# Attention: first passes of two units moved among the last projections, and last output rows through two banks

## The chip, the cores and the metric

One core of a Trainium2 chip runs the whole program. A NeuronCore has a matrix engine (TensorE, PE in the profile), three engines that work on rows of data (VectorE or DVE, ScalarE or ACT, GpSimd or POOL), a queue engine that here only issues DMAs (SyncE, SP), and 16 DMA engines. Each engine takes its instructions in the order in which they are written; semaphores order them against the other engines. Matrix products land in PSUM, which has eight banks per partition. The metric is the device time in microseconds: the median of 3 runs.

## The reference

A tower of four layers works on activations of 4 batches of 512 tokens of 256 channels. Each layer has a token or attention part and a feed-forward part, with layer norms between. The change touches the four softmax attentions in it, all of 16 heads of 16 channels. The first of them:

```python
q = (x @ wq).reshape(B, S, N_HEADS, HEAD_DIM).transpose(0, 2, 1, 3)
k = (x @ wk).reshape(B, S, N_KV_HEADS, HEAD_DIM).transpose(0, 2, 1, 3)
v = (x @ wv).reshape(B, S, N_KV_HEADS, HEAD_DIM).transpose(0, 2, 1, 3)
q = q * cos + _rotate_half(q) * sin
k = k * cos + _rotate_half(k) * sin
...
scores = jnp.einsum('bhqd,bhkd->bhqk', q, k) / jnp.sqrt(jnp.float32(HEAD_DIM))
causal = jnp.tril(jnp.ones((S, S), dtype=bool))
scores = jnp.where(causal, scores, -jnp.inf)
attn = jax.nn.softmax(scores, axis=-1)
out = jnp.einsum('bhqk,bhkd->bhqd', attn, v)
return out.transpose(0, 2, 1, 3).reshape(B, S, D) @ wo
```

The second is causal without the rotation, the third has neither mask nor rotation and has biases, the fourth is as the first. Below they are A0, A1, A2 and A3.

## The kernel before

All four are built by `stage_attention` (lines 821 to 1408). A stage has three parts.

*Projections.* For each of the 4 batches `project(b)` makes four tiles (queries and keys, two halves of the heads each; with the rotation each tile is two products, on a pair of banks `pj`) and then the values in `vb`. For tile k, with rotation, VectorE multiplies the two products by cosines and sines and adds them (`combine`, L1337 to L1344, giving F); without it ScalarE copies the product to F (L1275). Then F is split into three bf16 parts: ScalarE writes the high part (`high`, L1283), VectorE subtracts it (`leave`, L1352), ScalarE writes the middle part (L1287), GpSimd the low part (L1073). VectorE's `leave(k - 1)` stands behind `combine(k)`. SyncE writes the parts of each tile to DRAM (`store`, L985) and reads them back as the operands QS and KS of a unit (`load`, six DMAs, L945 and L948).

*Units.* A unit is a batch and a group of four heads, 16 in all. Its first pass (`first_pass`, L1094 and L1098) makes the scores in steps of one bank each, 11 steps with the causal mask and 16 without, and VectorE reduces each step to row maxima (`maxima`, L1307). GpSimd splits the maxima (`split`), TensorE transposes them (`turn_maxima`, L1131), ScalarE copies them (`take_maxima`), and SyncE moves them into QS (L955), so that the second pass (L1111) makes scores less the maximum. ScalarE takes exponentials, and TensorE weighs the values (`weigh`). The first passes of unit u + 2 are made during unit u. Those of units 0 and 1 stand between the projections and unit 0, in the loop ahead of `units(pe, turn)`; I call the stretch from the last tile to the second pass of unit 0 the head. On SyncE the loads of unit 2 stand between the last store and the maxima of unit 0.

*Output rows.* `out_rows(n)` (L1185) makes row block n on one bank `yp`; ScalarE copies it (L1265). Blocks 8 to 15 stand behind the last unit. Block 12 waits for the last scaling (L1069).

The banks: `at` 0 to 3 for first passes and projections, `bt` 0 and 1 for second passes and values, `pv` for the weighing, `my` for the transposed maxima and `yp`. The order is the order in which the code is written; no scheduler moves anything.

## Time and profile before

| what | value |
|---|---|
| median of 3 runs | 4466.15 us (4462.15 to 4476.09) |
| the profiled execution's own time | 4471.32 us |
| its span | 4469.3 us |
| PE busy | 3573.0 us, 80% |
| DVE busy | 2434.9 us, 54% |
| ACT busy | 1358.8 us, 30% |
| POOL busy | 1330.0 us, 30% |
| mean granted TensorE clock | 0.889 of full speed |

The profile is of one execution. Busy shares are means over all stages, so a stage has to be read from the timeline of each engine. A row of a timeline shows when a group of instructions starts, in microseconds from the span's start, how long it lasts, the engine, the line of the kernel and the operation, what it writes and reads, how many instructions it groups (x4), and in square brackets how long the engine was idle before it and what ended that wait. The granted clock, PEclk, is 1.00 at 2.4 GHz and 0.50 at 1.2 GHz. SPq is SyncE's queue: a row is the issue of a DMA, not its transfer.

### The profile page before, as it was taken

Reading aid. Unit: us, or ns where it says so; the run is one execution under the profiler, and the core shown is the slowest. Engines: PE = TensorE matmul, PEld = TensorE weight load, DVE = VectorE, ACT = ScalarE, POOL = GpSimd, SP = SyncE. Lnnn points to the kernel's source line nnn. Section 1 sums busy time; section 2 is a strip of 40 time slices with the busy share of each in tenths; the row PEclk is TensorE's granted clock in tenths of the full one; section 3 lists DMA queues with packets and bytes.
Section 4 is the critical chain, followed back from the end, with each engine's and each line's share of the span. In section 5 each row is a group of like instructions: output and inputs, shape, how many; then the busy total and the mean of one; then the engine's idle time right before and its main releaser. Section 6 shows DMA issues by size and latency. Waiting matters only on the chain. (4 is left out here: it accounts for less than half of the span.)

```text
span 4469.3 us, 53446 instructions
## 1 busy us (share of the span) xinstructions
PE 3573.0 (80%) x15202; PEld 2110.2 (47%) x15203; DVE 2434.9 (54%) x6744; ACT 1358.8 (30%) x3064; POOL 1330.0 (30%) x2223
## 2 busy tenths in 40 slices
PE   7788888888789789998697596788599579488767
PEld 5255555555644445555344264322244345266545
DVE  0599999999267611112476223587577411377232
ACT  2333333333225411111354111465335312211222
POOL 0288888888221200000212102111122110276000
PEclk9788888888889989999799698799799889799879
DMA  2323333232033110000331501321132120100000
GB/s 95 100 65 73 76 76 71 64 75 57 10 108 91 37 43 21 21 0 2 111 90 39 181 28 35 99 72 45 34 110 89 57 107 21 39 0 1 21 21 19
DMA packets 124155, 257.38 MB, mean 58 GB/s; under 512 B 18195, under 2 KB 82069, under 8 KB 119317
## 3 DMA queue, kind: packets, MB, share of 16 engines
q1 hardware_dynamic: 102980, 216.96, 17.7%
q10 hardware_dynamic: 17874, 29.40, 1.8%
q0 software_dynamic: 3072, 8.39, 0.6%
q8 instruction: 91, 1.49, 0.1%
q14 instruction: 138, 1.13, 0.1%
HBM read 211.19 MB, written 42.73 MB: 57 GB/s over the span
## 5 line engine op out<-in xcount | busy, mean ns | idle before, releaser
L1307 DVE TENSOR_REDUCE at_MX<-at_at 128x1 f32<-128x512 f32 (+3 forms) x784 | 466.6, 648 | 170.1 <-PE at_at L1098 120.1
L1248 ACT ACTIVATE at_EX<-at_bt 128x512 f32<-128x512 f32 (+1 forms) x784 | 424.6, 571 | 343.2 <-PE at_bt L1119 230.8
L597 PEld LDWEIGHTS cell_so<-cell_SQ,cell_ident 128*128 128x128 f32 x2048 | 428.2, 221 | 136.5 <-issue 111.5
L609 PE MATMUL cell_kb<-KN,cell_sel 128*128 128x512 f32 x512 | 345.2, 763 | 182.4 <-DVE cell_T L640 177.6
L597 PE MATMUL cell_so<-cell_SQ,cell_ident 128*128 128x128 f32 x2048 | 479.3, 396 | 5.5 <-POOL cell_SQ L709 5.5
L687 ACT ACTIVATE cell_S<-cell_T 128x128 f32<-128x128 f32 x1024 | 284.3, 278 | 643.9 <-DVE cell_T L647 641.5
L718 POOL TENSOR_TENSOR cell_BS<-cell_S,BT 128x128 f32<-128x128 f32 x1024 | 415.8, 406 | 178.2 <-ACT cell_S L687 117.7
L1573 PE MATMUL ex_first<-XT,ex_w 128*128 x896 | 406.5, 597 | 24.4 <-DMA ex_w<-in_e_w 14.4
L219 POOL TENSOR_TENSOR Y<-H,Y 128x1024 f32<-128x1024 f32 x33 | 87.1, 2667 | 962.5 <-POOLq L1539 827.5
L1111 PE MATMUL at_bt<-at_QS,at_KS 99*128 99x512 bf16 (+3 forms) x1024 | 289.1, 330 | 68.9 <-ACT at_EX L1248 59.9
L1094 PE MATMUL at_at<-at_KS,at_QS 96*128 96x512 bf16 (+3 forms) x1024 | 287.3, 336 | 35.3 <-DVE at_V L1358 16.2
L647 DVE TENSOR_TENSOR cell_T<-cell_BS,cell_T 128x128 f32<-128x128 f32 x1024 | 298.0, 291 | 23.8 <-POOL cell_BS L718 5.9
L635 DVE TENSOR_REDUCE cell_DL<-cell_T 128x4 f32<-128x132 f32 x1024 | 294.3, 287 | 17.8
L640 DVE TENSOR_TENSOR cell_T<-cell_DL,cell_kb 128x128 f32<-128x128 f32 x1024 | 296.3, 289 | 0.0
L627 DVE TENSOR_TENSOR cell_T<-cell_S,cell_kb 128x128 f32<-128x128 f32 x1024 | 286.0, 279 | 3.2 <-PE cell_kb L609 3.0
L1633 DVE TENSOR_TENSOR ex_HT<-ex_GA,ex_first 128x512 f32<-128x512 f32 x96 | 66.0, 688 | 378.0 <-ACT ex_GA L1608 378.0
L1573 PEld LDWEIGHTS ex_first<-XT,ex_w 128*128 128x128 f32 x896 | 171.7, 192 | 195.6 <-issue 190.1
L1331 DVE RECIPROCAL at_F<-at_F 128x512 f32<-128x512 f32 x64 | 213.6, 3342 | 78.0 <-DMA at_F<-share 78.0
L609 PEld LDWEIGHTS cell_kb<-KN,cell_sel 128*128 128x128 f32 x512 | 95.8, 225 | 310.3 <-DVE cell_T L640 291.6
L1583 PE MATMUL ex_yp<-ex_w,ex_HT 128*128 128x256 f32 x1024 | 239.0, 379 | 2.0 <-ACT ex_HT L1614 2.0
L1111 PEld LDWEIGHTS at_bt<-at_QS,at_KS 99*128 99x128 bf16 x1024 | 83.6, 97 | 320.3 <-ACT at_EX L1248 282.0
L1583 PEld LDWEIGHTS ex_yp<-ex_w,ex_HT 128*128 128x128 f32 x1024 | 193.7, 190 | 76.4 <-issue 55.0
(343 smaller groups left out, 5587.3 us busy)
## 6 DMA issues: line engine op xcount, KB each, us to landing
cell_QB<-queries SPq DMA_DIRECT2D x64, 512.0 KB, 7.7
Y<-queries SPq DMA_DIRECT2D x64, 512.0 KB
sp_w<-in_e_w ACTq DMA_DIRECT2D x28, 1024.0 KB, 8.5
at_F<-share SPq DMA_DIRECT2D x64, 256.0 KB
split_q<-at_parts SPq DMA_DIRECT2D x96, 128.0 KB
split_k<-at_parts SPq DMA_DIRECT2D x96, 128.0 KB
at_QS<-split_q SPq DMA_DIRECT2D x64, 192.0 KB
at_KS<-split_k SPq DMA_DIRECT2D x64, 192.0 KB
```

The lines of the kernel that those rows point to most:

```text
L597: mm = pe.matmul(so3, ident[:], SQ[(i - 1) % 2][:, :, :, j], start=(j == 0), stop=(j == HD - 1))
L609: pe.matmul(kb[g % 4][:], sel[i % 2][:], KN[:, 2 * pp:2 * pp + 2, :], start=True, stop=True).then_inc(kb_ready, 1)
L635: dve.tensor_reduce(DL[:, c, :], T1[t // TL % 2][:, t % TL, c, :, :], AX.X, ALU.add) \
L640: dve.tensor_tensor(h4(T2[:, 0, c, :]), DL[:, c, :].unsqueeze(2).to_broadcast([P, CH, HD]), h4(keys(t, c)), ALU.mult).then_inc(outer_done, 1)
L647: dve.tensor_tensor(T3[c][:, 0:CW], BS[:, c, :], T2[:, 0, c, :], ALU.subtract) \
L718: pool.tensor_tensor(h4(BS[:, c, :]), h4(S[(t - 1) % RING][:, c, :]), BT[:, c * CH:(c + 1) * CH, t:t + 1].to_broadcast([P, CH, HD]), ALU.m ...
L1094: mm = pe.matmul(bank[:, k * n:(k + 1) * n], QS[hg][0:QK_ROWS, h, qt * P:(qt + 1) * P], KS[hg][0:QK_ROWS, h, 0:n], start=(k == 0), stop=no ...
L1111: mm = pe.matmul(bank[:, k * w:k * w + n], KS[hg][0:MAX_ROWS.stop, h, kt * P:(kt + 1) * P], QS[hg][0:MAX_ROWS.stop, h, q0[kt]:T], start=(k ...
L1248: act.activation(EX[kt][:, heads[0]:heads[-1] + 1, :], src[:, :, 0:T - q0[kt]], ACT.Exp, scale=AD ** -0.5).then_inc(b_exp, 1)
L1307: dve.tensor_reduce(MX[hg % 2][:, qt, heads[0]:heads[-1] + 1], at[(NA * (NG * b + hg) + i) % 4][:, 0:len(heads) * n] .rearrange("p (h k) - ...
L1573: mm = pe.matmul(ps[:], w[i][:, k, f * P:(f + 1) * P], XT[:, k, ds(T * b, T)], start=(k == 0), stop=(k == KC - 1))
L1583: mm = pe.matmul(yp[j][:, 0:D], HT[:, f, j * P:(j + 1) * P], w2[i][:, f, :], start=(f == 0), stop=(f == FC - 1))
```

## The change

- In the last two batches the values are projected ahead of the tiles, and after each tile i of batch 2 the first-pass steps of unit 0 from NA*i/4 to NA*(i+1)/4 follow on TensorE; of unit 1 in batch 3. VectorE's reductions of them stand behind the same tile's `combine` and `leave`.
- These steps use banks `at2` and `at3` alone (`first_bank`); each waits for the reduction of the last step on its bank (`before`). The tiles use `at0`, `at1` and `bt0`, `bt1`, the values `pv` and `my`.
- The transposes of unit 0's maxima stand behind tile 14, and GpSimd's split of them ahead of tile 13's low part. ScalarE's copy of them stands ahead of tile 15.
- The loads of units 0 and 1 stand behind stores 5 and 7 instead of 6 and 8.
- Output rows 8 to 15 take banks `at0` and `at1` in turn, and wait for the copy of row n - 2.

```diff
--- before.py
+++ after.py
@@ -872,8 +872,24 @@
         my = s.ps("my", [P, 2, D])
         mt = my[:, 1, :].bitcast(BF16).rearrange("p (j t) -> p j t", t=P)
         yp = my[:, 0, :]
-        pj = [(at[0], at[1]), (at[2], at[3])]
-        vb = [bt[0][:].rearrange("p (j d) -> p j d", d=D), bt[1][:].rearrange("p (j d) -> p j d", d=D)]
+        pj = [(at[0], at[1]), (bt[0], bt[1])]
+        vb = [pv[:].rearrange("p (j d) -> p j d", d=D), my[:]]
+        early = 2 * NA
+
+        def first_bank(index):
+            return 2 + index % 2 if index < early else index % 4
+
+        def before(index):
+
+            return max((k for k in range(max(0, index - 6), index) if first_bank(k) == first_bank(index)), default=None)
+
+        def row_bank(n):
+            return yp if n < U - LAG else at[n % 2][:, 0:D]
+
+        def early_steps(b, i):
+
+            return range(NA * i // 4, NA * (i + 1) // 4) if b >= B - 2 else ()
+
         RB = F
         U = B * NG
         loaded = s.sem("loaded")
@@ -995,10 +1011,8 @@
                     sp.dma_start(wo[AD + 1:AD + 2, 0, :], out_bias.unsqueeze(0)).then_inc(bo_loaded, 16)
                 for k in range(4 * B):
                     store(k)
-                    if k == 6:
-                        load(0, 0)
-                    if k == 8:
-                        load(0, 1)
+                    if k in (5, 7):
+                        load(0, (k - 5) // 2)
                 units(sp, turn)
                 for k in range(U, U + 3):
                     share(k)
@@ -1069,11 +1083,12 @@
                     pool.tensor_tensor(part, part, RB[u % 2][:], ALU.mult).then_inc(ao_scaled, 1)
 
                 for k in range(4 * B):
+                    if k == 4 * B - 3:
+                        values(0, 0)
+                        split(0, 0)
                     pool.wait_ge(mid_ready, k + 1)
                     pool.tensor_tensor(parts[k % 4][:, 2, :], R[k % 2][:], parts[k % 4][:, 1, :], ALU.subtract) \
                         .then_inc(low_ready, 1)
-                values(0, 0)
-                split(0, 0)
                 units(pool, turn)
                 for u in range(U - 4, U):
                     scale(u)
@@ -1085,10 +1100,10 @@
 
                     index = NA * (NG * b + hg) + i
                     qt, heads = a_steps[i]
-                    bank = at[index % 4]
-                    if index >= 4:
-
-                        pe.wait_ge(a_max, index - 3)
+                    bank = at[first_bank(index)]
+                    if before(index) is not None:
+
+                        pe.wait_ge(a_max, before(index) + 1)
                     n = nk[qt]
                     for k, h in enumerate(heads):
                         mm = pe.matmul(bank[:, k * n:(k + 1) * n], QS[hg][0:QK_ROWS, h, qt * P:(qt + 1) * P],
@@ -1178,15 +1193,31 @@
                     b = n // TB
                     if n % TB == 0:
                         pe.wait_ge(ao_scaled, NG * (b + 1))
-                    pe.wait_ge(mt_ready, min(n + LAG + 2, U))
-                    if n:
-                        pe.wait_ge(y_copied, n)
+                    if n < U - LAG:
+                        pe.wait_ge(mt_ready, min(n + LAG + 2, U))
+                        if n:
+                            pe.wait_ge(y_copied, n)
+                    elif n >= U - LAG + 2:
+                        pe.wait_ge(y_copied, n - 1)
                     for g in range(NG):
-                        mm = pe.matmul(yp, AO[:, g, n * P:(n + 1) * P], wo[:, g, :],
+                        mm = pe.matmul(row_bank(n), AO[:, g, n * P:(n + 1) * P], wo[:, g, :],
                                        start=(g == 0), stop=(g == NG - 1))
                     mm.then_inc(y_mm, 1)
 
-                def project(b):
+                def project_values(b):
+                    for j in range(TB):
+                        if b and j % 2 == 0:
+                            pe.wait_ge(v_copied, 2 * b + j // 2 - 1)
+                        for c in range(KC):
+                            mm = pe.matmul(vb[j // 2][:, j % 2, :], X[:, c, b * T + j * P:b * T + (j + 1) * P],
+                                           w["v"][:, c, :], start=(c == 0), stop=(c == KC - 1))
+                        if j % 2:
+                            mm.then_inc(v_mm, 1)
+
+                for b in range(B):
+                    u = b - (B - 2)
+                    if u >= 0:
+                        project_values(b)
                     for i, (n, half) in enumerate(tiles):
                         k = 4 * b + i
                         if k >= 2:
@@ -1197,34 +1228,26 @@
                                 mm = pe.matmul(pj[k % 2][m][:], wm[:, c, half * P:(half + 1) * P],
                                                X[:, c, b * T:(b + 1) * T], start=(c == 0), stop=(c == KC - 1))
                             mm.then_inc(p_mm, 1)
-                    for j in range(TB):
-                        if b and j % 2 == 0:
-                            pe.wait_ge(v_copied, 2 * b + j // 2 - 1)
-                        for c in range(KC):
-                            mm = pe.matmul(vb[j // 2][:, j % 2, :], X[:, c, b * T + j * P:b * T + (j + 1) * P],
-                                           w["v"][:, c, :], start=(c == 0), stop=(c == KC - 1))
-                        if j % 2:
-                            mm.then_inc(v_mm, 1)
-
-                for b in range(B):
-                    project(b)
+                        if u >= 0 and i == 0:
+                            pe.wait_ge(qk_loaded[u], 16 * QK_LOADS)
+                            pe.wait_ge(loaded, 16)
+                            pe.wait_ge(identb_ready, 1)
+                            if causal:
+                                pe.wait_ge(drawn, masks_drawn[0])
+                        for step in early_steps(b, i):
+                            first_pass(0, u, step)
+                        if u == 1 and i == 2:
+                            pe.wait_ge(v_copied, 2 * B)
+                            turn_maxima(0, 0)
+                    if u < 0:
+                        project_values(b)
                 pe.wait_ge(p_free, 4 * B)
-                pe.wait_ge(v_copied, 2 * B)
-                pe.wait_ge(loaded, 16)
-                pe.wait_ge(identb_ready, 1)
-                if causal:
-                    pe.wait_ge(drawn, masks_drawn[0])
-                for hg in range(2):
-                    pe.wait_ge(qk_loaded[hg], 16 * QK_LOADS)
-                    for i in range(NA):
-                        if hg and i == NA // 2:
-                            turn_maxima(0, 0)
-                        first_pass(0, hg, i)
                 pe.wait_ge(drawn, drawn_all[0])
                 pe.wait_ge(ones_ready, 4)
                 if out_bias is not None:
                     pe.wait_ge(bo_loaded, 16)
                 units(pe, turn)
+                pe.wait_ge(a_max, NA * U)
                 for n in range(U - LAG, U):
                     out_rows(n)
 
@@ -1262,7 +1285,7 @@
                     if n < 0:
                         return
                     act.wait_ge(y_mm, n + 1)
-                    act.activation(Y[:, n, :], yp, ACT.Copy).then_inc(y_copied, 1)
+                    act.activation(Y[:, n, :], row_bank(n), ACT.Copy).then_inc(y_copied, 1)
 
                 def high(k):
                     i = k % 4
@@ -1288,11 +1311,13 @@
 
                 act.wait_ge(w_loaded, 16 * n_load)
                 for k in range(4 * B):
+                    if k == 2:
+                        act.wait_ge(loaded, 16)
+                        act.activation(identb[:], ident[:], ACT.Copy).then_inc(identb_ready, 1)
+                    if k == 4 * B - 1:
+                        take_maxima(0, 0)
                     high(k)
                     middle(k)
-                act.wait_ge(loaded, 16)
-                act.activation(identb[:], ident[:], ACT.Copy).then_inc(identb_ready, 1)
-                take_maxima(0, 0)
                 units(act, turn)
                 copy_out(U - 1)
                 for n in range(U - 1 - LAG, U):
@@ -1305,7 +1330,7 @@
                     dve.wait_ge(a_mm, NA * (NG * b + hg) + i + 1)
                     n = nk[qt]
                     dve.tensor_reduce(MX[hg % 2][:, qt, heads[0]:heads[-1] + 1],
-                                      at[(NA * (NG * b + hg) + i) % 4][:, 0:len(heads) * n]
+                                      at[first_bank(NA * (NG * b + hg) + i)][:, 0:len(heads) * n]
                                       .rearrange("p (h k) -> p h k", k=n),
                                       AX.X, ALU.max, negate=True).then_inc(a_max, 1)
 
@@ -1360,6 +1385,8 @@
 
                 dve.wait_ge(w_loaded, 16 * n_load)
                 for b in range(B):
+                    if b >= B - 2:
+                        take_values(b)
                     for i in range(4):
                         k = 4 * b + i
                         if turned:
@@ -1368,12 +1395,12 @@
                                 leave(k - 1)
                         else:
                             leave(k)
+                        for step in early_steps(b, i):
+                            maxima(0, b - (B - 2), step)
                     if turned:
                         leave(4 * b + 3)
-                    take_values(b)
-                for hg in range(2):
-                    for i in range(NA):
-                        maxima(0, hg, i)
+                    if b < B - 2:
+                        take_values(b)
                 units(dve, turn)
                 for u in range(U - 3, U):
                     invert(u)
```

What TensorE has in A0, batch 2, from its second tile on (a0_k, a0_kr) to the third (a0_q, a0_qr). Before:

```order
L1197 MATMUL at19977_at2<-XT,a0_k 128x512 [waits at19977_p_free]
L1197 MATMUL at19977_at2<-XT,a0_k 128x512
L1197 MATMUL at19977_at3<-XT,a0_kr 128x512 x2
L1197 MATMUL at19977_at0<-XT,a0_q 128x512 [waits at19977_p_free]
L1197 MATMUL at19977_at0<-XT,a0_q 128x512
L1197 MATMUL at19977_at1<-XT,a0_qr 128x512 x2
```

and now, with three steps of unit 0's first pass (KS0, QS0) between the tiles:

```order
L1228 MATMUL at19977_bt0<-XT,a0_k 128x512 [waits at19977_p_free]
L1228 MATMUL at19977_bt0<-XT,a0_k 128x512
L1228 MATMUL at19977_bt1<-XT,a0_kr 128x512 x2
L1109 MATMUL at19977_at2<-at19977_KS0,at19977_QS0 128x256 [waits at19977_a_max]
L1109 MATMUL at19977_at2<-at19977_KS0,at19977_QS0 128x256
L1113 MATMUL at19977_at2<-at19977_maska,at19977_identb 128x2x128
L1109 MATMUL at19977_at3<-at19977_KS0,at19977_QS0 128x384 [waits at19977_a_max]
L1113 MATMUL at19977_at3<-at19977_maska,at19977_identb 128x128
L1109 MATMUL at19977_at2<-at19977_KS0,at19977_QS0 128x384 [waits at19977_a_max]
L1113 MATMUL at19977_at2<-at19977_maska,at19977_identb 128x128
L1228 MATMUL at19977_at0<-XT,a0_q 128x512 [waits at19977_p_free]
```

The steps have moved here from behind the last values, and all three wait for reductions (a_max).

What VectorE has there, from the second tile's products to the third's sum. Before:

```order
L1337 TENSOR_TENSOR at19977_RA1<-at19977_at2,at19977_cs 128x512 [waits at19977_p_mm]
L1338 TENSOR_TENSOR at19977_RS1<-at19977_at3,at19977_cs 128x512
L1344 TENSOR_TENSOR at19977_F1<-at19977_RA1,at19977_RS1 128x512 [waits at19977_high_ready,at19977_p_free,at19977_rotated]
L1352 TENSOR_TENSOR at19977_R0<-at19977_F0,at19977_parts0 128x512 [waits at19977_low_ready,at19977_high_ready]
L1337 TENSOR_TENSOR at19977_RA0<-at19977_at0,at19977_cs 128x512 [waits at19977_p_mm]
L1338 TENSOR_TENSOR at19977_RS0<-at19977_at1,at19977_cs 128x512
L1344 TENSOR_TENSOR at19977_F0<-at19977_RA0,at19977_RS0 128x512 [waits at19977_high_ready,at19977_p_free,at19977_rotated]
```

and now:

```order
L1362 TENSOR_TENSOR at19977_RA1<-at19977_bt0,at19977_cs 128x512 [waits at19977_p_mm]
L1363 TENSOR_TENSOR at19977_RS1<-at19977_bt1,at19977_cs 128x512
L1369 TENSOR_TENSOR at19977_F1<-at19977_RA1,at19977_RS1 128x512 [waits at19977_high_ready,at19977_p_free,at19977_rotated]
L1377 TENSOR_TENSOR at19977_R0<-at19977_F0,at19977_parts0 128x512 [waits at19977_low_ready,at19977_high_ready]
L1332 TENSOR_REDUCE at19977_MX0<-at19977_at2 128x2 [waits at19977_a_mm]
L1332 TENSOR_REDUCE at19977_MX0<-at19977_at3 128x1 [waits at19977_a_mm]
L1332 TENSOR_REDUCE at19977_MX0<-at19977_at2 128x1 [waits at19977_a_mm]
L1362 TENSOR_TENSOR at19977_RA0<-at19977_at0,at19977_cs 128x512 [waits at19977_p_mm]
L1363 TENSOR_TENSOR at19977_RS0<-at19977_at1,at19977_cs 128x512
L1369 TENSOR_TENSOR at19977_F0<-at19977_RA0,at19977_RS0 128x512 [waits at19977_high_ready,at19977_p_free,at19977_rotated]
```

The reductions (MX0) stand behind the tile's sum F and the subtraction of the tile before.

What SyncE has in A0 from the store of tile 5 on. Before:

```order
L985 DMA split_k<-at19977_parts1 8x16x512 [waits at19977_low_ready]
L985 DMA split_k<-at19977_parts1 8x16x512 x2
L985 DMA split_q<-at19977_parts2 8x16x512 [waits at19977_low_ready]
L985 DMA split_q<-at19977_parts2 8x16x512 x2
L945 DMA at19977_QS0<-split_q 48x2048 [waits at19977_stored2,at19977_stored3,at19977_stored1,at19977_stored0]
L948 DMA at19977_KS0<-split_k 48x1x2048
```

and now:

```order
L1001 DMA split_k<-at19977_parts1 8x16x512 [waits at19977_low_ready]
L1001 DMA split_k<-at19977_parts1 8x16x512 x2
L961 DMA at19977_QS0<-split_q 48x2048 [waits at19977_stored2,at19977_stored3,at19977_stored1,at19977_stored0]
L964 DMA at19977_KS0<-split_k 48x1x2048
L961 DMA at19977_QS0<-split_q 32x2048
```

The loads of unit 0 have moved ahead of the store of tile 6 (parts2).

## Rows read from the trace of the kernel before

**Rows 1.** Timeline of PE, stage A0: start us, duration us, engine, line, work, [idle before].
```profile
1284.79 1.88 PE L1197 MATMUL at_at<-XT,a_q 128*128 128x512 f32 x4
...
1298.53 3.62 PE L1204 MATMUL at_bt<-a_v,XT 128*128 128x256 f32 x16
...
1315.71 3.62 PE L1204 MATMUL at_bt<-a_v,XT 128*128 128x256 f32 x16
...
1322.33 0.58 PE L1094 MATMUL at_at<-at_KS,at_QS 96*128 96x128 bf16 x4 [3.00 <-DVE at_V L1358]
...
1327.94 0.38 PE L1094 MATMUL at_at<-at_KS,at_QS 96*128 96x128 bf16 x4 [0.24 <-DVE at_MX L1307]
...
1335.64 0.38 PE L1111 MATMUL at_bt<-at_QS,at_KS 99*128 99x512 bf16 x1 [1.89 <-DMA at_QS<-at_MT]
```

**Rows 2.** Timeline of DVE in the same stretch of A0.
```profile
1286.58 1.28 DVE L1358 TENSOR_TENSOR at_V<-at_bt,at_bv 128x512 f32<-128x512 f32 x2
...
1315.91 0.69 DVE L1337 TENSOR_TENSOR at_RA<-at_at,at_cs 128x512 f32<-128x512 f32 x1 [0.76 <-PE at_at L1197]
...
1317.29 0.69 DVE L1344 TENSOR_TENSOR at_F<-at_RA,at_RS 128x512 f32<-128x512 f32 x1
...
1317.90 0.68 DVE L1352 TENSOR_TENSOR at_R<-at_F,at_parts 128x512 f32<-128x512 f32 x1
...
1319.80 1.22 DVE L1352 TENSOR_TENSOR at_R<-at_F,at_parts 128x512 f32<-128x512 f32 x1 [1.22 <-ACT at_parts L1283]
...
1323.37 12.26 DVE L1307 TENSOR_REDUCE at_MX<-at_at 128x4 f32<-128x512 f32 x22 [1.15 <-PE at_at L1098]
```

**Rows 3.** Timeline of SP's queue, DMA issues in A0.
```profile
1282.71 1.78 SPq L985 DMA_DIRECT2D split_k<-at_parts  x3
...
1324.77 0.48 SPq L945 DMA_DIRECT2D at_QS<-split_q  x1
...
1332.07 0.76 SPq L955 DMA_DIRECT2D at_QS<-at_MT  x1
```

**Rows 4.** Stretches: length, busy of five engines, granted clock (PEclk), DMA share, GB/s.
```profile
1331.00:1332.00 1.00, 0.97 (x9) 0.57 (x10) 1.00 (x3) 0.55 (x1) 0.40 (x1) 1.00 0.18 61
...
2871.90:2891.00 19.10, 17.55 (x36) 3.65 (x36) 18.38 (x32) 2.70 (x4) 2.72 (x7) 0.50 0.32 103
```

**Rows 5.** Timelines of A1: PE, ACT, DVE and SP, in this order.
```profile
2185.58 1.88 PE L1197 MATMUL at_at<-XT,a_q 128*128 128x512 f32 x4
...
2202.84 3.68 PE L1197 MATMUL at_at<-XT,a_q 128*128 128x512 f32 x4 [3.10 <-ACT at_F L1275]
...
2231.72 0.38 PE L1111 MATMUL at_bt<-at_QS,at_KS 99*128 99x512 bf16 x1 [2.02 <-DMA at_QS<-at_MT]
...
2212.29 0.67 ACT L1275 ACTIVATE at_F<-at_at,at_bc 128x512 f32<-128x512 f32 x1
...
2214.91 0.67 ACT L1275 ACTIVATE at_F<-at_at,at_bc 128x512 f32<-128x512 f32 x1
...
2216.27 0.69 DVE L1352 TENSOR_TENSOR at_R<-at_F,at_parts 128x512 f32<-128x512 f32 x1 [1.93 <-ACT at_parts L1283]
...
2220.71 0.47 SPq L945 DMA_DIRECT2D at_QS<-split_q  x1
```

**Rows 6.** Timelines of A2: PE, then DVE.
```profile
2840.77 1.88 PE L1197 MATMUL at_at<-XT,a_q 128*128 128x512 f32 x4
...
2891.28 1.06 PE L1111 MATMUL at_bt<-at_QS,at_KS 99*128 99x512 bf16 x2
...
2873.99 21.23 DVE L1307 TENSOR_REDUCE at_MX<-at_at 128x1 f32<-128x512 f32 x35 [0.72 <-PE at_at L1094]
```

**Rows 7.** Timeline of PE at the end of A0, output rows.
```profile
1520.46 1.99 PE L1185 MATMUL at_my<-a_o,at_AO 128*128 128x256 f32 x8
...
1523.02 1.97 PE L1185 MATMUL at_my<-a_o,at_AO 128*128 128x256 f32 x8 [0.56 <-ACT Y L1265]
...
1534.52 1.99 PE L1185 MATMUL at_my<-a_o,at_AO 128*128 128x256 f32 x8 [1.95 <-POOL at_AO L1069]
```

## The prediction

> **What bounds the kernel now.** I read the page first: TensorE is busy 80% of the span, but as an average over some twenty stages, so it says nothing about four attention stages. Then I read, for each engine, the timeline around the end of the projections, since the change touches only that stretch and the last output rows. I call the four stages A0, A1, A2 and A3. A0 and A3 rotate the queries and keys ("rope"), A1 and A2 don't; A2 has no causal mask (16 steps a unit, the others 11).
>
> In A0 the projections are bound by TensorE without a gap. Four tiles take 1284.79 to 1298.53, 3.43 us each, and the values take what is left of the 17.18 us to 1315.71, 3.44 us [rows 1]. Then the head begins: 22 first passes from 1322.33, bound by VectorE's 22 reductions (12.26 us, 0.56 each [rows 2]), and the second pass of unit 0 at 1335.64, which waits for the DMA of the maxima, not for a reduction [rows 1]. From tile 15's end as VectorE sees it (1315.91) the head is 19.7 us. The reader is to see that one thing stands behind it on SyncE: the last store, six loads of unit 2 from 1324.77, and only then the maxima at 1332.07 [rows 3]. In A1 and A2 a tile costs TensorE half, 1.72 us, and ScalarE sets the pace: two F copies start 2.62 us apart [rows 5].
>
> **The change, part by part.** I call a tile with the early steps behind it a slot.
>
> *Early first passes.* They have banks at2 and at3 alone, so step s waits until the reduction of step s-2 is done. Slots hold 2, 3, 3, 3 steps (A2: 4 each). The first two find free banks; the third needs the reduction of the first of its own slot. That reduction stands on VectorE behind the whole treatment of the tile that has just been made: 1.38 us from its first product to the sum F, 0.61 to the subtraction, 0.61 more until the reduction may start (1315.91, 1317.29, 1317.90 [rows 2]), then 0.69 for the reduction and about 0.15 to wake TensorE. So the third step starts 3.4 us after the tile, and the next tile stands behind it on TensorE's queue. Before, VectorE did all this beneath the next tile. With the step's own 0.27 and 0.20 from a tile's end to VectorE's start (1315.71 to 1315.91 [rows 1, 2]) a slot of three steps costs 3.9 us beyond its tile. This is the main term. Five such slots end before tile 15 is made: 19.5 us in A0. The other four steps there cost 0.3 each, 1.2 (bounds 0.2, and 0.51 from the 5.6 us that 11 steps took between 1322.33 and 1327.94 [rows 1]).
>
> *Values ahead of the tiles.* Batch 2's values now follow batch 1's directly, on the same two banks; their copy starts at 1286.58 and takes 1.28 for both [rows 2], so TensorE waits from 1284.79 to about 1287.4: 2.6 us. Batch 3's values, before hidden in the head's wait, now stand ahead of tile 15: 3.4. The transposes of unit 0's maxima add 0.3. Tile 15 is therefore 2.6 + 3.4 + 1.2 + 19.5 + 0.3 = 27.0 us later.
>
> *The loads* of unit 0 go one store earlier (1282.71 is store 5 [rows 3]). With tile 8 ending near 1294 they have about 9.5 us; I take no wait in A0.
>
> *The head that remains.* From tile 15 to the load of unit 2 it was 1324.77 - 1315.91 = 8.86 us; the three reductions now ahead of the last subtraction (1319.80, 3.9 after the tile; now about 4.6) make it 9.6. The maxima of unit 0 are then ready long before, but their DMA is issued behind the six loads, and the second pass also needs those loads. A load's time to land is not in a row: the DMA engines are still at 0.18 in 1331:1332 [rows 4], 7 us after it began, and it had landed by 1335.64, 10.9 after. I take 8.6, with 7 and 10.9 as ends. The head is 18.2 us, 1.5 less than 19.7. A0: +25.5; A3 has the same code: +25.5.
> The row for the maxima alone would give a shorter head: 1332.07 to 1335.64 is 3.6 us, so 9.6 + 3.4 + 3.6 = 16.6. The Trainium skill, "DMA: Bandwidth & Descriptors", section "Queues, rings and completion order", says that on each DMA engine the descriptors of one issuer's ring are consumed in order, so a small transfer behind six large ones cannot overtake them. By that rule 18.2 stands; otherwise 1.6 us less a stage. No row of before has the two back to back.
>
> *A1.* Counted from the F copies: VectorE's subtraction follows by 1.36 (2214.91, 2216.27 [rows 5]), the reduction 0.61 later, the third step at 2.8, the next tile at 3.1, the next F 1.72 + 0.20 later: 5.0 instead of 2.62. Batch 2 begins at 2185.58 [rows 5]; 2.0 for the values' bank (A0's wait, a little shorter since a batch is shorter here), 3.44 for them and 1.92 for tile 8 up to its F give F8 at 2192.9. F8 to F15: two slots of 2.6, four of 5.0, one with the values (3.1 + 3.44 + 1.92), 0.3: 34.0; 2.0 for unit 0's load, which has only 7.5 us here. F15 is 2228.9. Then 5.8 to the load of unit 2 (2214.91 to 2220.71) and 8.6: 2243.3 against 2231.72 [rows 5]: +11.6.
> *A2.* The fourth step waits for a second reduction: F to F 5.6. From 2840.77 F8 is 2848.1; six slots of 5.6, one of 9.0 and 0.5 give F15 at 2891.2, and the second pass 2905.6 against 2891.28 [rows 6]: +14.3. Together 51.0 + 11.6 + 14.3 = +76.9.
>
> *Last rows through two banks.* A row starts every 2.53 to 2.56 us: 1.97 of matmuls and 0.56 of waiting for ScalarE's copy [rows 7]. The wait goes, and the last matmul's end, about 0.25, then overlaps with the next row: 0.81 a row. But row 12 waits for the last scaling (1534.52 [rows 7]), whose chain is untouched, so rows 8 to 11 only wait longer there. Rows 13 to 15 gain 3 x 0.81 = 2.4. The idle time ahead of row 12 grows from 1.95 to some 5 us, and half clock would take 1.7 back. I take -0.7 in three stages and -2.4 in A1, where the row before showed a slow row 12: -4.5 (bounds -9.7 and 0).
>
> *TensorE's clock.* A gap of 3.10 us in A1 was followed by four matmuls in 3.68 us that take 1.88 at 2.4 GHz [rows 5]: they ran at 1.2 GHz. A gap of 1.95 in the tail wasn't [rows 7]. In A2's head, TensorE at 1.2 GHz waited for a reduction at nearly every step and was still granted 0.50 over 19 us [rows 4]. The stalls now made are 2.9 us in A0 and A3 (3.4 less two short steps), 2.3 in A1 and A2. Slow stretches of about 3.4 us cost at most 1.7 each. For six stalls a stage I take 1.3 each, 8 us, in A0 and A3; in A1 and A2 full half clock would cost 5 x 2.2 + 2 x 2.5 + 7 = 23 us, and I take half, 12 each. Together +40 (bounds 5 and 65). The Trainium skill, "TensorE: Matmul & The Clock Gate", Part 1, says that the throttled state is the default and activity releases it; rows 4 and 5 agree. What that rule would make at its extreme is a rival below.
>
> Sum: 76.9 - 4.5 + 40 = +112. The profiled execution took 4471.3 us (span 4469.3), so 4584 by its own time; it lies 5.2 above the median, and against the median of 4466.15 the forecast is 4578 us.
>
> **The rivals.**
> 1. *Stalls, but no price of the clock.* For it: the 1.95 us gap of the tail. Against it: each gap near 3 us in the stages was followed by a slow stretch. +77 - 4.5 = +72: 4538 us.
> 2. *Half clock through all of batches 2 and 3.* For it: 19 us at 0.50 in A2's head. Against it: in A0 and A3 a tile keeps TensorE busy for 3.4 us or more without a gap. A0 and A3 would pay 34 each (8 tiles and 2 values twice as long), A1 and A2 23 and 22: 72 + 113, 4651 us.
> 3. *No stall: VectorE has reduced the first step before the third is due.* Then A0 and A3 pay 2.6 + 3.4 + 22 x 0.3 - 1.5 = 11 each, A1 and A2 gain about 3 and 6, the tail 4.5: +8, 4474 us, no change to be measured. Against it: the reduction stands behind the tile's own products on one in-order queue.
> 4. *Faster.* The head is really bound by its reductions, not by the DMA path. All of them go from the end, 3 x 12.3 + 19.4 = 56 us (in A2 32 reductions of 0.61 [rows 6]), less 28 for the steps' TensorE time among the tiles, less 5 for the tail: -34, 4432 us. It decides where the second pass follows the last maxima by less than the store, loads and maxima DMA take. For it: the head is full of reductions. Against it: rows 1 and 3, where the last wait is a DMA that stands behind store 15.
>
> **How the numbers follow.** My forecast 0.57, rival 1 0.25, rival 2 0.08, rival 3 0.05, rival 4 0.05. The time is the likeliest case's, 4578. Its own range, by the clock's and load's bounds, is 4540 to 4612; reaching to rival 1 with its smaller head makes 4528 to 4612. Faster by over 0.3% has 0.05 (rival 4), within 0.3% 0.05 (rival 3), slower 0.90; 0.3% is about what a measurement of this kernel can tell from no change.
>
> **What would show it.** In the profile after: in A0, matmuls of the first pass (L1109) that wait 2 to 3 us for a reduction, five times before tile 15; slots some 7.3 us long; a wait of about 2.6 us for the values' copy at batch 2; the second pass of unit 0 near 1335.64 + 25.5 to 34, waiting for a DMA; more time at 1.2 GHz in these stretches; the last rows 1.7 us apart until row 12, which starts no earlier against the last scaling. It would be wrong if the third step of a slot starts within 1 us of its tile, if the second pass comes earlier than before against the stage's start, or if any of the time lies outside these stretches.

## The result, and the profile after

The changed kernel takes 4591.57 us (median of 4 runs, 4588.89 to 4597.95) and the kernel before, measured beside it, 4468.32 us: a ratio of 1.0277 (95% interval 1.0262 to 1.0293), or +123 us. The forecast was +112. I keep the prediction's names: stages A0 to A3, a slot (a tile and the early steps behind it), the head (from the last tile to the second pass of unit 0).

The page of the changed kernel, three of its groups of instructions (line, engine, work, count | busy us, mean ns | idle before, what ended most of it), and below them the two groups of TensorE as they were before:
```profile
L1332 DVE TENSOR_REDUCE at_MX<-at_at 128x1 f32<-128x512 f32 (+3 forms) x784 | 470.8, 648 | 234.1 <-PE at_at L1113 168.9
...
L1126 PE MATMUL at_bt<-at_QS,at_KS 99*128 99x512 bf16 (+3 forms) x1024 | 290.1, 331 | 125.1 <-DMA at_QS<-at_MT 61.3
...
L1109 PE MATMUL at_at<-at_KS,at_QS 96*128 96x512 bf16 (+3 forms) x1024 | 283.3, 331 | 82.2 <-DVE at_MX L1332 75.4
```
```profile
L1111 PE MATMUL at_bt<-at_QS,at_KS 99*128 99x512 bf16 (+3 forms) x1024 | 289.1, 330 | 68.9 <-ACT at_EX L1248 59.9
L1094 PE MATMUL at_at<-at_KS,at_QS 96*128 96x512 bf16 (+3 forms) x1024 | 287.3, 336 | 35.3 <-DVE at_V L1358 16.2
```
The busy times have hardly moved; the idle ones have. First passes (L1109, before L1094) now wait 82.2 us in all and not 35.3, of which 75.4 for reductions. Second passes (L1126, before L1111) wait 125.1 us and not 68.9, of which 61.3 for the DMA of the maxima.

The timeline of TensorE in A0, which answers to [rows 1]:
```profile
1285.98 2.72 PE L1212 MATMUL at_pv<-a_v,XT 128*128 128x256 f32 x8 [2.35 <-DVE at_V L1383]
...
1302.40 0.34 PE L1109 MATMUL at_at<-at_KS,at_QS 96*128 96x384 bf16 x1 [2.82 <-DVE at_MX L1332]
1302.64 1.93 PE L1228 MATMUL at_at<-XT,a_q 128*128 128x512 f32 x4
...
1309.52 0.39 PE L1109 MATMUL at_at<-at_KS,at_QS 96*128 96x512 bf16 x1 [2.79 <-DVE at_MX L1332]
1309.81 1.93 PE L1228 MATMUL at_bt<-XT,a_k 128*128 128x512 f32 x4
...
1342.30 0.61 PE L1109 MATMUL at_at<-at_KS,at_QS 96*128 96x512 bf16 x1 [2.79 <-DVE at_MX L1332]
1343.46 3.78 PE L1228 MATMUL at_bt<-XT,a_k 128*128 128x512 f32 x4
...
1369.87 0.58 PE L1126 MATMUL at_bt<-at_QS,at_KS 99*128 99x512 bf16 x1 [16.39 <-DMA at_QS<-at_MT]
```
The values of batch 2 wait 2.35 us for their bank. The third step of a slot waits 2.8 us for the reduction of its slot's first step, five times before tile 15. From one tile to the next is 7.17 us (1302.64 to 1309.81), where it was 3.43. After the first two of these gaps TensorE is still at full clock: four matmuls take 1.93 us. After the fifth they take 3.78 us, so TensorE is at 1.2 GHz (after the third and the fourth it is for a part of the way). The second pass starts behind a wait of 16.39 us for the maxima.

VectorE in the same place shows why the third step waits: the two products and the sum F of tile 9 and the subtraction of tile 8 all stand ahead of the three reductions.
```profile
1299.07 0.69 DVE L1362 TENSOR_TENSOR at_RA<-at_bt,at_cs 128x512 f32<-128x512 f32 x1 [0.94 <-PE at_bt L1228]
1299.68 0.68 DVE L1363 TENSOR_TENSOR at_RS<-at_bt,at_cs 128x512 f32<-128x512 f32 x1
1300.45 0.69 DVE L1369 TENSOR_TENSOR at_F<-at_RA,at_RS 128x512 f32<-128x512 f32 x1
1301.06 0.69 DVE L1377 TENSOR_TENSOR at_R<-at_F,at_parts 128x512 f32<-128x512 f32 x1
1301.66 1.73 DVE L1332 TENSOR_REDUCE at_MX<-at_at 128x2 f32<-128x512 f32 x3
```

At the end of A0, rows 12 to 15, which answer to the last of [rows 7], and below them unit 0's load in A1:
```profile
1571.12 10.18 PE L1203 MATMUL at_at<-a_o,at_AO 128*128 128x256 f32 x32 [5.47 <-POOL at_AO L1083]
...
2231.62 0.40 PE L1109 MATMUL at_at<-at_KS,at_QS 96*128 96x128 bf16 x4 [2.51 <-DMA at_KS<-split_k]
```
The four rows have no gap of 0.56 between them any more, but they start behind a wait of 5.47 us, where it was 1.95, and the first step of A1 waits 2.51 us for its operands.

The queue of SyncE in A0, last store, first DMA of unit 2's load, and maxima, against [rows 3]:
```profile
1356.74 1.78 SPq L1001 DMA_DIRECT2D split_k<-at_parts  x3
1358.56 0.48 SPq L961 DMA_DIRECT2D at_QS<-split_q  x1
...
1362.01 0.77 SPq L971 DMA_DIRECT2D at_QS<-at_MT  x1
```
VectorE's start on tile 15, from which the prediction counts the head:
```profile
1349.71 0.69 DVE L1362 TENSOR_TENSOR at_RA<-at_bt,at_cs 128x512 f32<-128x512 f32 x1 [5.97 <-PE at_bt L1228]
```
The maxima are issued at 1362.01 and the second pass starts at 1369.87, 7.9 us later; before it was 3.6.

By stage, against each stage's first matmul, from the two timelines of TensorE. "Last tile" is the start of the last group of its matmuls:

| | A0 | A1 | A2 | A3 |
|---|---|---|---|---|
| last tile, before / after | 66.8 / 101.2 | 49.0 / 75.7 | 48.5 / 87.9 | 66.8 / 102.4 |
| second pass of unit 0, before / after | 88.5 / 124.0 | 74.3 / 96.4 | 78.7 / 108.2 | 87.3 / 126.0 |
| second pass later by | 35.6 | 22.1 | 29.6 | 38.6 |
| forecast for that | 33.5 | 23.6 | 26.3 | 33.5 |
| stage's last row ends later by | 38.5 | 21.2 | 27.0 | 42.2 |

The last line sums to 128.9 us. The two spans differ by 121.7; what lies outside the four stages was 7.2 us shorter in this execution, about the scatter of the runs. So, within that scatter, the whole loss is made in these four stages, and nearly all of it ahead of the second pass.

### The profile page after: what moved, and what is told of

Read it like the earlier page. It is cut to its first block and busy times, and to the rows that moved or that the text cites. A ratio compares the mean times of both kernels' runs of the same rounds, so it can differ in the third digit from the quotient of the medians.

```text
span 4591.0 us, 53427 instructions
## 1 busy us (share of the span) xinstructions
PE 3594.5 (78%) x15202; PEld 2131.6 (46%) x15203; DVE 2434.9 (53%) x6744; ACT 1360.0 (30%) x3064; POOL 1332.8 (29%) x2223
## 5 line engine op out<-in xcount | busy, mean ns | idle before, releaser
L1126 PE MATMUL at_bt<-at_QS,at_KS 99*128 99x512 bf16 (+3 forms) x1024 | 290.1, 331 | 125.1 <-DMA at_QS<-at_MT 61.3
L1109 PE MATMUL at_at<-at_KS,at_QS 96*128 96x512 bf16 (+3 forms) x1024 | 283.3, 331 | 82.2 <-DVE at_MX L1332 75.4
L635 DVE TENSOR_REDUCE cell_DL<-cell_T 128x4 f32<-128x132 f32 x1024 | 293.6, 287 | 17.8
L1126 PEld LDWEIGHTS at_bt<-at_QS,at_KS 99*128 99x128 bf16 x1024 | 84.0, 98 | 375.0 <-ACT at_EX L1271 279.2
```

Of the source, the lines that this page charges most:

```text
L635: dve.tensor_reduce(DL[:, c, :], T1[t // TL % 2][:, t % TL, c, :, :], AX.X, ALU.add) \
L1126: mm = pe.matmul(bank[:, k * w:k * w + n], KS[hg][0:MAX_ROWS.stop, h, kt * P:(kt + 1) * P], QS[hg][0:MAX_ROWS.stop, h, q0[kt]:T], start=(k ...
```

## The experiments

Ratios are to the kernel before, measured beside each; stage times are counted from the stage's first matmul.

**e1_tail: the last rows alone.** The kernel before with the change's edit of the last rows only; its core:
```diff
-                        mm = pe.matmul(yp, AO[:, g, n * P:(n + 1) * P], wo[:, g, :],
+                        mm = pe.matmul(row_bank(n), AO[:, g, n * P:(n + 1) * P], wo[:, g, :],
```


> The kernel before, with one part of the change alone: the last four output rows of each stage through two banks. The trace of the changed kernel shows rows 12 to 15 taking 9.9 to 10.2 us behind a wait of 5.2 to 5.5 us for GpSimd's last scaling, as long as before within a microsecond. My theory: this part is worth nothing; 4468 us, within 4 us of the kernel before. Rival, the end of the range that the prediction worked out (9.7 us gained over four stages, hidden in the changed kernel by other losses): 4458 us.

Measured 4465.8 us, ratio 0.9994 (0.9985 to 1.0003): no difference clear of the scatter, though the interval, -6.7 to +1.3 us, is too wide to rule out the -4.5 of the forecast. Its TensorE rows at the end of A0:
```profile
1519.07 7.07 PE L1192 MATMUL at_at<-a_o,at_AO 128*128 128x256 f32 x32
1531.20 8.68 PE L1192 MATMUL at_at<-a_o,at_AO 128*128 128x256 f32 x32 [5.06 <-POOL at_AO L1073]
```
Against [rows 7], the copies' gaps of 0.56 are gone: rows 8 to 11 take 7.07 us together. But row 12 is released by GpSimd's scaling, so they only wait longer for it, 5.06 us and not 1.95, and the four rows behind that gap take 8.68 us, where four at full clock take 7.07. From the start of row 12 to the end of row 15 the four stages take 9.6, 11.0, 9.6 and 9.6 us before, 8.7, 8.6, 9.3 and 10.0 in this execution, and 10.2, 10.1, 10.0 and 9.9 in the changed kernel. So in the changed kernel the clock takes back all that the second bank saves; here some 3 us are left.

**e3_no_steps and e2_two_steps: how much hangs on the steps.** Both have the changed kernel's banks, values, loads and last rows. The first makes no step early, the second two in each slot; the others, and the maxima's split, turn and copy, stand behind the last tile as before. The core of both:
```diff
-            return range(NA * i // 4, NA * (i + 1) // 4) if b >= B - 2 else ()
+            slot = 4 * (b - (B - 2)) + i
+            return range(PER * slot, PER * (slot + 1)) if b >= B - 2 else ()
```


> The changed kernel with no early step at all: banks, order of the values, loads and last rows as in the changed kernel, all first passes of the first two units behind the last tile. My theory: only the values' wait of 2.4 us and the values' own 3.4 us stand in front of the last tiles of each stage, and part of it comes back in the head: 4468 to 4490 us. Rival (the values and banks carry the loss): above 4540 us.

> The changed kernel with two early steps in a slot instead of two or three (16 of 22 early, the other six and the maxima's split, turn and copy behind the last tile, as in the kernel before), so that no step waits for a reduction of its own slot. My theory (the stall on the third step, repeated in five slots, and the half clock that its gaps bring, carry most of the loss): the second pass of unit 0 starts about 10 us later than before in the stages with rotation instead of 36 to 39, and the total is 4480 to 4500 us. Rival (the banks, the order of the values and the place of the loads carry it): about 4570 us, within 25 us of the changed kernel.

No early step: 4484.5 us, ratio 1.0044 (1.0028 to 1.0060). The last tile of A0 comes at 72.9, not 66.8: +6.1, where the prediction had 2.6 + 3.4 for the values. Two steps a slot: 4498.9 us, 1.0068 (1.0052 to 1.0083). No step waits over 0.7 us for a reduction inside a slot; in A0 the last tile is at 78.4, and the second pass comes at 100.5, +12 against before. So most of the loss lies between two steps a slot and the changed kernel, and banks, values, loads and last rows together cost some 17 us. (e2 also has five steps fewer before tile 15, and its maxima are split later, so the third step's own share is for e4 to show.) But even with the stalls gone early steps gain nothing: in A0 the transposes wait 8.23 us for GpSimd's split of the maxima, which stands behind the last tile here, and the second pass another 7.01 us for the maxima's DMA.

**e4_reduce_first: the third step's wait taken away.**
```diff
+                        for step in early_steps(b, i):
+                            maxima(0, b - (B - 2), step)
                         if turned:
                             combine(k)
                             if i:
                                 leave(k - 1)
                         else:
                             leave(k)
-                        for step in early_steps(b, i):
-                            maxima(0, b - (B - 2), step)
```


> The changed kernel with one edit on VectorE: the reductions of a slot's early steps stand ahead of the rotation's sum and the remainder of the same tile, not behind them. My theory: the third step's wait for its bank falls from 2.8 us to under 1 us, in five slots of each stage with rotation, and with it the gaps that come before the stretches at half clock; tile 15 comes 15 to 20 us earlier in those stages, 8 to 15 in the others, and the total is 4530 us (4515 to 4550). Rival 1 (the wait is only moved: the next tile then waits for its banks behind the late rotation): 4580 to 4595 us. Rival 2 (the half clock comes from the smaller matmuls between the tiles and not from the gaps): stalls go, clock stays, 4560 to 4570 us.

Measured 4531.5 us, 1.0147 (1.0130 to 1.0163), as expected: 60 us of the loss go with the order of two groups of instructions on VectorE. TensorE in A0:
```profile
1302.29 0.34 PE L1109 MATMUL at_at<-at_KS,at_QS 96*128 96x384 bf16 x1 [0.56 <-DVE at_MX L1332]
...
1307.04 0.39 PE L1109 MATMUL at_at<-at_KS,at_QS 96*128 96x512 bf16 x1 [0.43 <-DVE at_MX L1332]
...
1360.02 0.58 PE L1126 MATMUL at_bt<-at_QS,at_KS 99*128 99x512 bf16 x1 [20.93 <-DMA at_QS<-at_MT]
```
The waits are 0.4 to 0.6, not 2.8. One new wait has come up: the transposes ahead of tile 14 now wait for GpSimd's split of the maxima, and in A0 half clock follows it:
```profile
1331.86 0.38 PE L1146 MATMUL at_my<-at_identb,at_MP 128*12 128x128 bf16 x4 [1.90 <-POOLq L1057]
1332.18 3.45 PE L1228 MATMUL at_bt<-XT,a_k 128*128 128x512 f32 x4
```
The sums over four stretches, one a stage, from its first matmul to the end of tile 15's, of the kernel before, of the changed kernel and of this one (length, then busy us of each engine):
```profile
sum 238.94, PE 224.18 PEld 115.20 DVE 140.61 ACT 82.62 POOL 71.56; mean PE 56.05 PEld 28.80 DVE 35.15 ACT 20.66 POOL 17.89
```
```profile
sum 378.43, PE 302.37 PEld 153.07 DVE 197.99 ACT 93.02 POOL 83.45; mean PE 75.59 PEld 38.27 DVE 49.50 ACT 23.25 POOL 20.86
```
```profile
sum 311.55, PE 275.16 PEld 142.11 DVE 198.01 ACT 91.52 POOL 81.83; mean PE 68.79 PEld 35.53 DVE 49.50 ACT 22.88 POOL 20.46
```
The stretches are 66.9 us shorter than the changed kernel's. TensorE's idle time fell from 76.1 to 36.4, by 39.7; its busy time, for the same matmuls, by 27.2. That second number is the clock: stalls cost 40 us by themselves and 27 more by the lower clock behind them. Rival 2, that the small matmuls and not the gaps bring 1.2 GHz, falls. Of the 67 us, 60 arrive, because the heads grew by 7.2 in all (from the end of tile 15's matmuls to the second pass 22.4, 18.8, 18.8 and 23.3, in the changed kernel 20.2, 17.8, 17.2 and 21.0): VectorE's products, sum and last subtraction of tile 15 now all stand behind the reductions, and in A0 the second pass waits 20.93.

**e5_loads_early and e7_both: the six loads ahead of the maxima.** e5 is the changed kernel, e7 is e4, both with:
```diff
-                    if k in (5, 7):
+                    if k in (5, 7, 9, 11):
                         load(0, (k - 5) // 2)
...
-                    if after(b, hg, 2):
+                    if after(b, hg, 2) and NG * b + hg >= 2:
```


> The changed kernel with one edit on SyncE's queue: the loads of units 2 and 3 are issued behind stores 9 and 11, not in the turns of units 0 and 1, so that the maxima of unit 0 follow store 15 directly. My theory (in the head, the small copy of the maxima waits on the ring behind six loads of unit 2, which the changed kernel shows landing 11.3 to 11.9 us after their issue): the second pass of unit 0 comes 7 to 8 us sooner after tile 15 in each stage, the total is about 4563 us (4555 to 4575; in the two stages without rotation, part may be lost to stores that wait behind these loads). Rival (the head is bound by VectorE's reductions or by PE itself, and the wait moves elsewhere): 4585 to 4595 us.

> The changed kernel with both edits: VectorE's reductions first, and the loads of units 2 and 3 issued early. If the two costs are of separate causes they add: 4531 us less about 30, so 4500 us (4492 to 4512). Rival (they overlap, since with the reductions first the head's wait of 17 to 22 us is for store 15 and not for the loads): 4525 to 4535 us.

e5 takes 4548.5 us, 1.0187 (1.0167 to 1.0207): 43 us less than the changed kernel, where I expected 28 (at most 36). e7 takes 4506.0 us, 1.0094 (1.0077 to 1.0111), 25 less than e4, inside the expectation. The queue of SyncE and TensorE's second pass, both of e7 in A0:
```profile
1343.05 1.78 SPq L1001 DMA_DIRECT2D split_k<-at_parts  x3
1344.88 0.78 SPq L971 DMA_DIRECT2D at_QS<-at_MT  x1
...
1347.65 0.58 PE L1126 MATMUL at_bt<-at_QS,at_KS 99*128 99x512 bf16 x1 [12.26 <-DMA at_QS<-at_MT]
```
The maxima's DMA takes 2.8 us from issue to the second pass with only the store ahead of it, where it took 7.9 behind the loads in the changed kernel. From the end of tile 15's matmuls to the second pass it is 11.7, 8.5, 8.5 and 11.6 us in e5's stages, against 20.2, 17.8, 17.2 and 21.0: 35.7 us in all, 9 a stage where I expected 7 to 8. The other 8 us lie ahead of the end of tile 15, where only the place of two loads was changed. The same sum for e5:
```profile
sum 370.09, PE 295.46 PEld 150.25 DVE 198.10 ACT 92.91 POOL 83.32; mean PE 73.86 PEld 37.56 DVE 49.53 ACT 23.23 POOL 20.83
```
Idle 74.6, nearly as in the changed kernel (76.1), but 6.9 us less of busy time for the same matmuls: the granted clock of the stretch was 0.94 in A0 and 0.93 in A3, where the changed kernel had 0.90 in both. In A0 and A3 together there are ten gaps of 2.8 us before tile 15; TensorE fell below full clock behind seven of them in the changed kernel and behind four in e5. Why these fell better I can't say.

**e6_best: each cost taken away.** Values of the last two batches behind the batch's first tile; early steps in slots 9 to 15 and a last few behind tile 15; reductions first except where the values are; a third bank in A1 and A2; load of unit 2 behind store 11, of unit 3 behind store 15; maxima of unit 0 behind store 12. Its core:
```diff
+            u, j = divmod(k - (4 * B - 7), 4)
+            return [(u, step) for step in range(NA * j // 4, NA * (j + 1) // 4)] if u >= 0 else []
...
-                    if k in (5, 7):
-                        load(0, (k - 5) // 2)
+                    if k in (5, 7, 11, 15):
+                        load(0, (5, 7, 11, 15).index(k))
+                    if k == 12:
+                        maxima(0, 0)
```


> A version in which each cost found so far is taken away: values of the last two batches behind the tile that opens the batch, early steps in slots 9 to 16 (no stage waits for its load), reductions ahead of the rotation's sum, a third bank where there is no rotation, the load of unit 2 behind store 11, the maxima of unit 0 behind store 12 and so ahead of tile 15. My theory: the second pass of unit 0 starts about 5 us after tile 15's matmuls; against the kernel before, the two stages with rotation end within 3 us, the two without it gain 8 to 14 us each, the total is 4448 us (4435 to 4465). Rival 1 (the wait for the load of unit 2, which stands ahead of the second pass, takes the place of the one for the maxima): 4470 to 4490 us. Rival 2 (half clock stays in the slots): 4480 to 4500 us.

Measured 4461.4 us, 0.9987 (0.9976 to 0.9998): faster than before by 0.1%, barely outside the scatter, and 13 us short of the 4448 expected. Second passes come at 88.5, 65.1, 67.0 and 90.0 (before 88.5, 74.3, 78.7, 87.3), but the stages end 4.8 us later, 4.2 earlier, 12.9 earlier and 11.9 later, where I expected A0 and A3 within 3 us of before and 8 to 14 us gained in A1. Which of the edits gives how much of the 45 us over e7 was not separated. In A3, unit 1 waits:
```profile
3312.47 0.38 PE L1131 MATMUL at_bt<-at_QS,at_KS 99*128 99x512 bf16 x1 [2.48 <-DMA at_KS<-split_k]
```
That is the load of unit 3, issued behind store 15. Rival 1 of this run was right in kind: a load took the maxima's place in the wait, a unit later than I put it.

**e9_loads and e10_split.** e9 is e6 with
```diff
-            return [(u, step) for step in range(NA * j // 4, NA * (j + 1) // 4)] if u >= 0 else []
+            return [(u, step) for step in range(-(-NA * j // 4), -(-NA * (j + 1) // 4))] if u >= 0 else []
...
-                    if k in (5, 7, 11, 15):
+                    if k in (5, 7, 11, 13):
```
and e10 has e9's stage for A1 and A2 and the stage of the kernel before for A0 and A3.

> The previous version (e6_best) with two edits: the load of unit 3 goes behind store 13, not 15, and the slots take 3, 3, 3 and 2 early steps of a causal unit, not 2, 3, 3 and 3, so that the slot with the values and the one behind tile 15 have only two. In the trace of e6_best unit 1's second pass waits 2.5 to 2.8 us for the load of unit 3, and the third step waits 2.55 and 2.73 us for a reduction in those two slots. My theory: these waits are what the two stages with rotation lose after the last tile; each of them gains 4 to 7 us over e6_best, the stage without rotation and with the mask 2 to 4 us, the total is 4448 us (4442 to 4455). Rival (the waits are only covered by others, as the share of the exponentials on ScalarE, and the stages' ends stay): 4458 to 4465 us.

> The two stages with rotation in the order of the kernel before, word for word, the two without it as in e9_loads. My theory (the stages without rotation have TensorE waiting for ScalarE and for stores, so early steps cost nothing there; those with rotation have TensorE busy in nearly all of it, so early steps bring nothing): only A1 and A2 gain, 6 to 8 and 13 us, the total is 4448 us (4443 to 4453), level with e9_loads. Rival (the stages with rotation gain as well once their waits are gone): e9_loads is over 5 us faster than this one.

e9: 4451.6 us, 0.9960 (0.9947 to 0.9973). e10: 4450.0 us, 0.9957 (0.9942 to 0.9972). Over e6, e9's stages end 2.6, 3.4, -1.6 and 7.1 us earlier, less than the 4 to 7 expected in A0. Both beat both kernels, by 0.4% against before, and can't be told apart. The stages A1 and A2 end 7.6 and 11.4 us earlier than before in e9, 10.1 and 10.3 in e10. In A0 and A3 of e9 the second pass comes 4.4 and 3.1 us earlier than before and the stage ends 2.2 and 4.8 later. That isn't a loss: A0 and A3 of e10 are the code of before, and in its execution they end 3.1 and 4.6 us later, so a stage's time differs by this much from execution to execution. The whole kernels say the same: e9, with early steps in A0 and A3, and e10, without, take the same time, so early steps bring nothing there. Where those 4.4 us went stands on VectorE and ScalarE, in A0, first of e9, then of before:
```profile
1332.22 1.23 DVE L1386 TENSOR_TENSOR at_R<-at_F,at_parts 128x512 f32<-128x512 f32 x1
1333.48 0.63 ACT L1319 ACTIVATE at_parts<-at_R 128x512 bf16<-128x512 f32 x1 [1.29 <-DVE at_R L1386]
1334.13 1.28 ACT L1280 ACT_TABLE_LOAD   x1
1335.42 1.09 ACT L1280 ACTIVATE at_EX<-at_bt 128x512 f32<-128x512 f32 x2
```
```profile
1321.06 0.63 ACT L1287 ACTIVATE at_parts<-at_R 128x512 bf16<-128x512 f32 x1 [1.29 <-DVE at_R L1352]
...
1332.06 1.28 ACT L1248 ACT_TABLE_LOAD   x1
1336.11 1.13 ACT L1248 ACTIVATE at_EX<-at_bt 128x512 f32<-128x512 f32 x2 [2.77 <-PE at_bt L1119]
```
Before, ScalarE had done tile 15 and loaded the table of the exponentials while it waited for the second pass. In e9 the second pass is there at 1329.68, but ScalarE still waits for VectorE's last subtraction of tile 15, copies it and only then loads the table; the first exponentials come 89.8 us into the stage, where before they came at 88.9. The edge of the head has moved from the DMA to tile 15's own chain on VectorE and ScalarE. In A1 and A2 the gain stays. There TensorE was busy for 88% and 87% of the stretch up to tile 15 before (44.7 of 50.8 us and 44.2 of 50.7), in A0 and A3 for 98% and 99%; that the early steps fill these waits is my reading of it.

## Why the prediction was right, point by point

*The slot.* The main term held: the third step was forecast to wait 2.9 us in A0 and waits 2.79 to 2.82; a slot of three steps was put at 7.3 us and is 7.17. e4 shows that the cause is the place of the reductions on VectorE's queue: putting them first takes 60 us off. Rival 3 (no stall) and rival 4 (faster) fall with the waits of 2.8 us themselves.

*Values ahead of the tiles.* 2.6 of waiting was 2.35, and e3 gives 6.1 for waiting and values together against 6.0.

*Tile 15 in A0.* Forecast 27.0 by slots and values and 8 by the clock. VectorE begins it at 1349.71, before at 1315.91 [rows 2]; the stage's first matmuls are at 1245.85 and 1247.17, so it is 35.1 us later. That it meets the 35.0 so closely is partly luck: up to the end of tile 15 TensorE is busy there for 86.4 us, before for 67.5, and 9.1 of that is moved work, so by this estimate about 10 us are the clock, and the slots and values come to about 25.

*The clock.* Forecast +40 in four stages (5 to 65). An estimate of the whole: up to the end of tile 15 TensorE is busy for 302.4 us, before for 224.2. What has moved ahead of tile 15 takes about 37 at full clock: batch 3's values, 3.45 us in each stage; 85 early steps at 0.22 to 0.45 us each, 22.4; and the transposes, 0.8. That leaves about 41 for the clock. e4 shows that 27 of it hang on the third step's gaps, and e5 that nearly the same gaps can cost 7 less. So the mechanism and the size of the sum held, the even share for every stall did not: in A0 the first two gaps of 2.8 us were followed by matmuls at full clock (1302.64, 1309.81), the last by half clock (1343.46). Rivals 1 and 2 were its two ends, and neither came.

*The head.* From VectorE's start on tile 15 it was 19.7 us, the forecast was 18.2, and it is 20.2 (1349.71 to 1369.87). The missed step is the load's time to land. From its issue (1358.56) to the second pass it is 11.3 us and not 8.6, beyond even the upper bound of 10.9; in A1, A2 and A3 11.9, 11.4 and 12.1. The other piece, from tile 15 to the load, was put at 9.6 and was 8.9. What followed from order on the queue held: the maxima's own DMA took 7.9 us behind six loads and 2.8 without them, as e7 shows. The Trainium skill, "DMA: Bandwidth & Descriptors", section "Queues, rings and completion order", says that one issuer's ring is consumed in order on each DMA engine; these two numbers agree. That the maxima can't overtake the loads at all was my own inference from it; the runs show the longer time and not the order of landing.

*A1 and A2.* Forecast 23.6 and 26.3, measured 22.1 and 29.6. Unit 0's load was waited for 2.51 us in A1 (forecast 2.0), and also 2.83 in A2 and 0.96 in A3, where the sum had nothing for it.

*The last rows.* Forecast -4.5. In the changed kernel rows 12 to 15 take 40.1 us over the four stages, before 39.8, so +0.3. The missed step is the rows behind the scaling. I let rows 13 to 15 keep part of their gain; behind the longer gap ahead of row 12 they run at half clock for part of their way, 9.9 to 10.2 us for four rows that take 7.07 at full clock.

*The sum.* The second passes come 125.9 us later in all, forecast 116.9: 9.0 missed, in A0, A2 and A3. From there to the end of the last rows 3.0 more are lost (0.3 in rows 12 to 15, the rest among the units), forecast -4.5: 7.5 missed. Outside the stages the execution is 7.2 us shorter, which is scatter and so luck. 112.4 + 9.0 + 7.5 - 7.2 = 121.7, by which the spans differ. The forecast of 4578 is 0.3% under the 4591.6 measured.

Still open is why equal gaps bring half clock in one execution's stretch and not in another's.

## What to carry to other kernels

Work moved into what looks like an engine's idle time pays only if its partner's answer stands early on the partner's queue: read what is ahead of each answering instruction, and with two banks ask what the third step waits for. Before moving work out of a head, look at the wait that ends it; here it was a DMA behind a store and six loads, and all the versions that beat the kernel before (e6, e9, e10) issue the load of unit 2 earlier wherever they make early steps. Move work into the stages whose engine waits (A1 and A2), and leave alone those in which it is busy (A0 and A3).

## What the runs showed of the hardware

- The same small DMA (12 KB) needs 2.7 to 2.9 us from issue to its reader with only a store of 384 KB issued just ahead of it (four stages of e5), and 7.8 to 8.7 us directly behind six loads of 768 KB (four stages of the changed kernel).
- The six DMAs of a unit's load (two each of 192, 128 and 64 KB) took 11.3 to 12.1 us in the changed kernel from the first issue until the second pass that needs them and the maxima behind them.
- Gaps of 0.4 to 0.6 us in front of a matmul were followed by full clock throughout A0's slots in e4 and e9 (granted clock 0.98 in A0's stretch of e9); gaps of 2.8 us were followed by less than full clock in seven of ten cases in the changed kernel's A0 and A3 and in four of ten in e5's. The gap of 1.90 us ahead of tile 14 was followed by four matmuls in 3.45 us in e4's A0 and in 1.98 us in e7's A3.
- ScalarE's table load of 1.28 us costs nothing while ScalarE waits for its operand anyway (before, A0); with the second pass 4.4 us earlier it stood on the path (e9, A0).
